# Pick weights moved from the token lists to the residual addition, with a reordered head on TensorE and half of the first one-hots on ScalarE

## The diff under test

Three things are done. The pick weights leave the lists: the list matrix has NB columns instead of 2 NB, the output eviction is a plain copy, and the results are weighted where they are added to x, tile by tile. In stage 0, ScalarE builds pieces 2 and 3 of the one-hots as Relu(1 - |low - lane|). In the head TensorE computes the ranks before the second QKV product and the list before the last two groups' transposes and scores and the last two QKV products; the exponentials of the attention's features move to other slots, in four blocks instead of two (two instead of four pairs stay in the head), and the Gelu table is loaded in the head. The diff, with the shape changes that follow from it cut:

```diff
...
@@ -54,8 +55,8 @@
 RESULTS_ADD_AT = (5, 6, 8, 9)
 STORE_AT = (13, 14, 15, 16)
 QKV_FROM = 4
-FEATURES_AT = (0, 1, 2, 3, 12, 13) + tuple(range(15, 35, 2))
-EXP_AT = {7: range(4, 10), 20: range(10, 16)}
+FEATURES_AT = (0, 1, 4, 5, 6, 7, 8, 9, 10, 12, 13, 14, 16, 18, 20, 22)
+EXP_AT = {3: range(2, 6), 6: range(6, 9), 9: range(9, 13), 12: range(13, 16)}
 O_SCALES_AT = (LAG + 21, LAG + 37)
 O_NORM_AT = (LAG + 22, LAG + 39)
 O_NORM_TILES = (4, 2)
...
@@ -607,15 +601,17 @@
             def list_chunk(s, k):
 
                 hot, pick = one_hots(s)
-                out = bank[(M_BANK, 7)[s // 2]][:, 0:2 * NB]
+                out = bank[(M_BANK, 7)[s // 2]][:, 0:NB]
                 pe.wait_ge(list_built, CHUNKS * s + k + 1)
+                if s == 0 and k >= ACT_HOT:
+                    pe.wait_ge(hot_built, k - ACT_HOT + 1)
                 if k == 0:
                     pe.wait_ge(ranks_read, s + 1)
                     if s >= 2:
                         pe.wait_ge(proj_ready, (s - 1) * HG)
                     after(pe, list_read, s)
                 for i in range(k * PIECE, (k + 1) * PIECE):
-                    ins = mm(out, hot[:, i * P:(i + 1) * P], pick[:, i * 2 * NB:(i + 1) * 2 * NB], start=(i == 0),
+                    ins = mm(out, hot[:, i * P:(i + 1) * P], pick[:, i * NB:(i + 1) * NB], start=(i == 0),
                              stop=(i == 2 * HT - 1))
                 if k == CHUNKS - 1:
                     ins.then_inc(list_psum, 1)
...
@@ -864,15 +860,26 @@
                 for g in gru_outs(slot, 0):
                     gru_out(g)
 
-            scores(0)
+            for g in range(HG + 1):
+                if g < HG:
+                    to_channels(0, g)
+                if g > 0:
+                    score(g - 1)
             to_qkv(0)
+            ranks(0)
             to_qkv(1)
-            ranks(0)
-            scores(1)
+            to_channels(0, HG)
+            to_channels(0, HG + 1)
+            score(HG)
+            score(HG + 1)
+            for k in range(CHUNKS):
+                list_chunk(0, k)
+            to_channels(0, HG + 2)
+            to_channels(0, HG + 3)
+            score(HG + 2)
+            score(HG + 3)
             to_qkv(2)
             to_qkv(3)
-            for k in range(CHUNKS):
-                list_chunk(0, k)
             pe.wait_ge(score_read, 2)
             pe.wait_ge(dw_in, 16)
             ffn(0)
...
@@ -939,15 +946,31 @@
             fn(idle[:], idle[:], ACT.Tanh)
             for t in range(HT + 1, NT, 2):
                 normalise(0, t)
+            def one_hot(k):
+
+                hot, pick = one_hots(0)
+                act.wait_ge(low_ready, 1)
+                for i in range(k * PIECE, (k + 1) * PIECE):
+                    ins = fn(hot[:, i * P:(i + 1) * P], lane[:], ACT.Abs, bias=low[:, i:i + 1], scale=-1.0)
+                ins.then_inc(hot_far, 1)
+                mine = hot[:, k * PIECE * P:(k + 1) * PIECE * P]
+                act.wait_ge(hot_far, k - ACT_HOT + 1)
+                fn(mine, mine, ACT.Relu, bias=ones[:, 0:1], scale=-1.0).then_inc(hot_built, 1)
+
             evict_qkv(0)
             evict_qkv(1)
             gap(0)
-            for g in range(HG, B):
-                evict_xT(0, g)
+            evict_xT(0, HG)
+            evict_xT(0, HG + 1)
+            for k in range(ACT_HOT, CHUNKS):
+                one_hot(k)
+            for u in range(2):
+                exponentials(u)
+            fn(idle[:], idle[:], ACT.Gelu)
+            evict_xT(0, HG + 2)
+            evict_xT(0, HG + 3)
             evict_qkv(2)
             evict_qkv(3)
-            for u in range(QKV_FROM):
-                exponentials(u)
 
             def evict_q(g):
                 act.wait_ge(qT_psum, g + 1)
...
@@ -988,10 +1011,7 @@
                 if n >= NYB:
                     act.wait_ge(y_out[n % NYB], 16 * (n // NYB))
                 src = bank[X_BANK][:, 3 * P:4 * P] if n < NX else bank[Y_BANK][:, (n % 2) * P:(n % 2 + 1) * P]
-                s, b = divmod(n, NB)
-                if b == 0:
-                    act.wait_ge(list_read, s + 1)
-                fn(yb[n % NYB], src, ACT.Identity, scale=slot_wgt[s % 2][:, b:b + 1]).then_inc(y_ready, 1)
+                fn(yb[n % NYB], src, ACT.Copy).then_inc(y_ready, 1)
 
             def gelu(n):
                 if n < N0:
...
@@ -1061,7 +1081,6 @@
 
             def ffn(s):
                 first, behind = s * NB, BEHIND[s]
-                fn(idle[:], idle[:], ACT.Gelu)
                 evict_x(first)
                 evict_x(first + 1)
                 for b in range(NB + behind):
...
@@ -1227,10 +1246,6 @@
                 yield v.tensor_tensor(out=scan, in0=scan, in1=before, op=ALU.add)
                 yield v.tensor_tensor(out=dest.rearrange("p (e t) -> p e t", e=E), in0=ends,
                                       in1=r8[4][:].unsqueeze(2).to_broadcast([P, E, HT]), op=ALU.add)
-                dve.wait_ge(gap_tanh, s + 1)
-                w0, w1 = wgt[s % 2][:, 0:HT], wgt[s % 2][:, HT:2 * HT]
-                c.add(v.tensor_scalar(w0, rs[5][:], -0.5, 0.5, ALU.mult, ALU.add))
-                c.add(v.tensor_scalar(w1, rs[5][:], 0.5, 0.5, ALU.mult, ALU.add))
                 for k, oh in enumerate((oh1, oh2)):
                     yield v.tensor_tensor(out=three(cand), in0=three(oh),
                                           in1=dest.rearrange("p (e t) -> p t e", e=E), op=ALU.mult)
...
@@ -1244,8 +1259,12 @@
                                       in1=r8[2][0:1, :].unsqueeze(1).to_broadcast([1, NB, E]), op=ALU.is_ge)
                 yield v.tensor_reduce(out=bexf[:], in_=three(cmpb), axis=AX.X, op=ALU.add)
                 v.tensor_scalar(bex[s][:], bexf[:], float(E - 1), None, ALU.min).then_inc(blocks_ready, 1)
+                dve.wait_ge(gap_tanh, s + 1)
+                c.add(v.tensor_scalar(w0, rs[5][:], -0.5, 0.5, ALU.mult, ALU.add))
+                c.add(v.tensor_scalar(w1, rs[5][:], 0.5, 0.5, ALU.mult, ALU.add))
                 if s >= 2:
                     after(dve, combT_psum, s - 2)
+                    c.wait()
                     yield v.tensor_tensor(out=three(eq_), in0=three(oh1), in1=w0.unsqueeze(2).to_broadcast([P, HT, E]),
                                           op=ALU.mult)
                     yield v.tensor_tensor(out=three(cand), in0=three(oh2), in1=w1.unsqueeze(2).to_broadcast([P, HT, E]),
...
@@ -1268,19 +1287,21 @@
                 yield v.tensor_copy(dsti[0][:], dst[:])
                 yield v.tensor_scalar(dsti[1][:], dsti[0][:], sh, sh, ALU.logical_shift_right, ALU.logical_shift_left)
                 yield v.tensor_copy(base[:], dsti[1][:])
-                yield v.tensor_tensor(out=low[:], in0=dst[:], in1=base[:], op=ALU.subtract)
+                c.wait()
+                v.tensor_tensor(out=low[:], in0=dst[:], in1=base[:], op=ALU.subtract).then_inc(low_ready, 1)
                 yield v.scalar_tensor_tensor(out=away[:], in0=token_row[:], scalar=float(s % 2 * HT * P), in1=dst[:], op0=ALU.add,
                                              op1=ALU.subtract)
                 for k in range(CHUNKS):
                     mine = slice(k * PIECE, (k + 1) * PIECE)
-                    at, to = pick[:, mine, 0:NB], pick[:, mine, NB:2 * NB]
-                    yield v.tensor_tensor(out=to, in0=block_at[:].unsqueeze(1).to_broadcast([P, PIECE, NB]),
+                    at = pick[:, mine, :]
+                    yield v.tensor_tensor(out=at, in0=block_at[:].unsqueeze(1).to_broadcast([P, PIECE, NB]),
                                           in1=per_token(base[:, mine], NB), op=ALU.is_equal)
-                    yield v.tensor_tensor(out=at, in0=to, in1=per_token(away[:, mine], NB), op=ALU.mult)
-                    yield v.tensor_tensor(out=to, in0=to, in1=per_token(wgt[s % 2][:, mine], NB), op=ALU.mult)
                     c.wait()
-                    ins = v.tensor_tensor(out=hot[:, mine, :], in0=lane[:].unsqueeze(1).to_broadcast([P, PIECE, P]),
-                                          in1=per_token(low[:, mine], P), op=ALU.is_equal)
+                    ins = v.tensor_tensor(out=at, in0=at, in1=per_token(away[:, mine], NB), op=ALU.mult)
+                    if s > 0 or k < ACT_HOT:
+                        c.link(ins)
+                        ins = v.tensor_tensor(out=hot[:, mine, :], in0=lane[:].unsqueeze(1).to_broadcast([P, PIECE, P]),
+                                              in1=per_token(low[:, mine], P), op=ALU.is_equal)
                     ins.then_inc(list_built, 1)
                     yield True
 
...
@@ -1354,8 +1374,8 @@
             advance(places(0))
             advance(build_list(0))
             advance(experts(0))
+            advance(read_list(0))
             read_scores(1)
-            advance(read_list(0))
 
             def router_norm():
                 c.link(v.tensor_tensor(out=rank[0:E, 0:D], in0=sim[:], in1=sim[:], op=ALU.mult))
...
@@ -1484,9 +1504,16 @@
                 else:
```

(21 more changed lines are left out.)

## The program it belongs to

```python
xn = layernorm(x)
x = x + linear_attention(xn) + experts_0(xn)     # 16 heads, causal; gate, up and down products
xn = layernorm(x)
x = x + min_gru_two_layers(xn) + experts_1(xn)   # W1, gelu, W2, with biases

# experts: the two best scores of a token choose, their softmax weighs
topw, sel = top_k(scores, 2); topw = topw / sum(topw)
out[t] = topw[t, 0] * expert[sel[t, 0]](xn[t]) + topw[t, 1] * expert[sel[t, 1]](xn[t])
```

## Baseline

| | |
|---|---|
| median of 3 runs | 726.07 us (723.97 to 734.76) |
| profiled execution | 734.63 us, span 732.8 us |
| busy in the span | TensorE 630.0, its weight loads 540.9, VectorE 496.6, GpSimd 391.6, ScalarE 285.0 us |
| chain that ended last | TensorE 61%, VectorE 15%, issue 8%, DMA 7%, GpSimd 4%, ScalarE 3% |
| granted TensorE clock | 0.952 of full, mean |

### Profiler output for the unedited kernel

How to read it: one execution, slowest core, us unless ns; L and a number is a source line. 1 busy time by engine, 2 the same in 40 slices (tenths; PEclk the granted TensorE clock), 3 DMA queues, 4 the chain that set the end, 5 groups by cost and what they waited for, 6 DMA issues and landing times.

```text
span 732.8 us, 14935 instructions
## 1 busy us (share of the span) xinstructions
PE 630.0 (86%) x4379; PEld 540.9 (74%) x4379; DVE 496.6 (68%) x1050; ACT 285.0 (39%) x686; POOL 391.6 (53%) x374
## 2 busy tenths in 40 slices
PE   1995989799999979999799999888988988988870
PEld 1784879687787857779699988677878866777770
DVE  5681877788989997997837767677568346742223
ACT  3430352225222223323374455524543446634330
POOL 5403433756676644655346545367666645667751
PEclk9977999999999989999999999999989989999995
DMA  7506443344333332845687543554633436454416
GB/s 203 196 5 221 143 140 108 117 113 133 111 113 108 112 105 76 224 136 150 193 274 211 150 141 101 148 162 146 189 117 123 130 111 191 141 161 143 145 52 179
DMA packets 69738, 104.81 MB, mean 143 GB/s; under 512 B 9464, under 2 KB 43552, under 8 KB 69536
## 3 DMA queue, kind: packets, MB, share of 16 engines
q1 hardware_dynamic: 57744, 82.39, 38.1%
q0 software_dynamic: 9984, 20.47, 9.1%
q10 hardware_dynamic: 1936, 1.01, 0.6%
HBM read 87.32 MB, written 16.52 MB: 142 GB/s over the span
## 4 chain that ended last, share of the span: by engine, by line
PE 61%; DVE 15%; issue 8%; DMA 7%; POOL 4%; ACT 3%; DVEq 1%; SPq 1%; ACTq 0%; POOLq 0%
PE ps L768 13%; PE ps L791 12%; PE ps L775 8%; PE ps L632 7%; DMA fsc<-sorted_tokens,tokens 5%; PE ps L618 4%; PE ps L594 3%; POOL results L524 3%; PE ps L750 2%; PE ps L836 2%; PE ps L837 2%; POOL fsc L517 2%; PE ps L574 2%; DVE fsc L1579 2%; DVE scr L1371 1%
## 5 line engine op out<-in xcount | busy, mean ns | idle before, releaser
L524 POOL DMA_INDIRECT results<-fsc,rows x156 | 160.4, 1028 | 229.5 <-ACT fsc L994 213.3
L517 POOL DMA_INDIRECT fsc<-sorted_tokens,tokens x156 | 163.0, 1045 | 75.9 <-issue 45.3
L768 PE MATMUL ps<-fsc,wsb 128*128 128x128 f32 x1248 | 171.5, 281 | 0.2
L768 PEld LDWEIGHTS ps<-fsc,wsb 128*128 128x128 f32 x1248 | 154.8, 195 | 7.9 <-issue 5.6
L1579 DVE TENSOR_TENSOR fsc<-ps,b1T 128x512 f32<-128x512 f32 x78 | 53.7, 689 | 111.0 <-PE ps L768 105.6
L791 PE MATMUL ps<-big,fsc 128*128 x624 | 87.8, 285 | 11.1 <-issue 6.5
L1004 ACT ACTIVATE fsc<-fsc 128x512 f32<-128x512 f32 x78 | 49.2, 630 | 115.7 <-DVE fsc L1579 114.2
L994 ACT ACTIVATE fsc<-ps,slot_wgt 128x128 f32<-128x128 f32 x156 | 56.1, 359 | 97.2 <-PE ps L791 97.2
L983 ACT ACTIVATE fsc<-ps 128x128 f32<-128x128 f32 x156 | 42.8, 274 | 128.4 <-PE ps L750 128.0
L775 PE MATMUL ps<-fsc,wsb 128*128 128x128 f32 x624 | 84.3, 279 | 8.3 <-DVE fsc L1574 8.3
L1574 DVE TENSOR_TENSOR fsc<-ps,fsc 128x512 f32<-128x512 f32 x78 | 53.7, 688 | 55.2 <-PE ps L775 51.2
(11 more groups left out here) (224 smaller groups left out, 841.3 us busy)
## 6 DMA issues: line engine op xcount, KB each, us to landing
wsb<-in_gu SPq DMA_DIRECT2D x78, 512.0 KB, 3.7
wsb<-in_w SPq DMA_DIRECT2D x78, 256.0 KB, 3.0
big<-results SPq DMA_DIRECT2D x24, 256.0 KB, 4.9
sorted_tokens<-xn SPq DMA_DIRECT2D x16, 256.0 KB, 2.5
fsc<-sorted_tokens,tokens POOLq DMA_INDIRECT x156, 2.9
results<-fsc,rows POOLq DMA_INDIRECT x156, 2.7
x<-in_x SPq DMA_DIRECT2D x4, 512.0 KB, 7.8
dw<-in_dw SPq DMA_DIRECT2D x1, 2048.0 KB, 8.4
```

What stands on the lines that cost most here:

```text
L517: pool.indirect_dma_start(xg[n % NXG], None, stores[s % 2], bass.IndirectOffsetOnAxis(ap=tokens[s % 2][:, b:b + 1].bitcast(u32), axis=0))\
L524: pool.indirect_dma_start(res_d, bass.IndirectOffsetOnAxis(ap=rows[n // NB % 2][:, n % NB:n % NB + 1].bitcast(u32), axis=0), yb[n % NYB], ...
L768: ins = mm(bank[at][:, cols(fc)], ws[n % NWS][:, cols(fc)], xgT[n % NXT], start=True, stop=True)
```

## Expected

The head's path was taken to end on TensorE, fed by ScalarE, VectorE and the lists. 726 less 8 in the head, plus 1 at the end, less about 1 for evictions: 718 us, 8 times in 10 between 711 and 727.

## On the chip

Change in run time: +1.5%.

The kernel after takes 738.39 us (median of 4 runs, 737.75 to 740.15) against 728.04 us (median of 4, 723.97 to 734.76) before: the ratio is 1.0149 with a 95% interval of 1.0106 to 1.0193. In all later comparisons its median stayed between 729 and 732 us.

What follows compares the result with a forecast made beforehand.

Steps and rivals of the forecast that it cites:

- the 8 us forecast in the head: Stage 0 head: QKV, transposes and scores fill the gather's latency; first expert product near 59 us instead of 66.5, 8 us less.
- The additions: Weighted residual additions, eight on 128 columns instead of two on 512: about 1 us more at the end, elsewhere cancelled.
- the shorter list builds: Outside the end of the kernel, shorter builds of the lists were to cancel the cost of the weighted additions.
- The ranks: Head: ranks come right after the first QKV product, so VectorE starts about 2.6 us earlier.
- ScalarE's last piece: Head: ScalarE needs about 4.3 us for each of two one-hot pieces from near 37.4 us; last at about 46.2 us.
- the 52 us that the prediction allowed: Head: the list ends at 48 us, or at 52 us if TensorE stays at its low clock.
- half the columns gain nothing "by themselves": Head: list products have half the columns but as many weight loads, which set their 0.116 us each, so no gain.
- That a gain in the head reaches the end: Whole kernel: the sum took the head's 8 us in full off the total of 726 us.
- The exponentials: After the head: two blocks of six become four of three or four; about 6 us before, 6 to 7 us after.
- The shorter evictions: Evictions of the expert outputs become shorter: about 1 us less in the total.

## Afterwards

### Why the prediction was wrong

The forecast was 718 us, 8 us less in the head and next to nothing elsewhere. The kernel took 738.4 us against 728 us. The main cause is the weighted residual addition, cut into 128-column instructions on VectorE: with each group's eight additions replaced by two of 512 columns with a constant weight (which leaves the pick weights out), and all else of the change kept, the kernel took 731.5 us, a ratio to the kernel before of 1.0043 instead of 1.0149. That accounts for some 7 of the 10 us lost against the kernel before. With the weights moved alone, in the old order, the kernel took 739.2 us. The other half of the miss is the 8 us forecast in the head, which did not reach the end.

**The additions: mis-sized, and wrongly set off.** The prediction gave them 1 us at the end and said that elsewhere they cancel with the shorter list builds. One of 128 columns starts 0.281 us after the last on average ((2.31 - 0.345) / 7, with 0.345 us for a single one), one of 512 columns 0.72 us. A group therefore costs 0.9 us more, 14 us over sixteen groups. From the traces of before and after, 2.1 us of it lie at the end (6.86 us of additions and waits became 8.99), 2.5 us in the slots of stage 2 that hold additions, 1.5 us in those of stage 3 and none in stage 1: 6.1 us. The kernel with whole groups took 6.4 us less than the change at the same three places, and about 7 us less in all. In those slots VectorE also has the next product's input to make, and TensorE waits for it: in stage 2 for 2.2 us, where before it waited 0.5 us (and 1.8 us more for gathered tokens). The forecast saving would have come in other slots, where the lists are built. In those of stages 1 and 2 TensorE waited for nothing before (407.3 to 434 and 558.7 to 571 us), so a shorter build had nothing to give back, and nothing cancels. Not all of the 6.1 us can be seen as loss in the two traces, whose spans differ by 3.1 us only: the kernel after was quicker elsewhere in stage 2, and the traced run of the kernel before was near the longest of its runs. By the Trainium skill ("VectorE: DVE Perf Modes", section "The TRN2 errata — SBUF-src ops pay a fixed extra latency per instruction") an instruction that reads SBUF pays a fixed latency, which a single large tile pays once and many small tiles pay each. The trace agrees: a quarter of the columns takes 39% of the start-to-start time (0.281 of 0.72 us). How much of this is the operand with one weight per row, which the small instructions also have, is not separated.

**The head: the forecast gain came, for everything but TensorE.** The ranks were 2.5 us earlier (2.6 forecast) and ScalarE's last piece was ready at 44.5 us (46.2 forecast). The list products then took 13.9 us at a granted clock of 0.50, worse than the 52 us that the prediction allowed for their end at the low clock (53.7 us; twice the 7.4 us of before, from their start at 39.9 us, would have made it 54.7), and the clock stayed low until 61.5 us, in the QKV products behind them. The step that failed is that half the columns gain nothing "by themselves": they also lost the clock. In the old order, directly behind QKV products, 64 products of 39 columns fell from 0.95 to 0.50 on the way and took 10.5 us, where 78 columns had kept 1.00 and taken 7.3 us. So the first expert product started at 67.7 us instead of 66.6, where 59 had been forecast. Of the 8 us forecast, 1.3 us were there at the first eviction of an expert output (73.8 against 75.1 us), and none at the first of stage 1 (298.6 us in both).

**That a gain in the head reaches the end.** This step failed as well. With the two QKV products put back before the list, the first expert product came at 63.2 us, 4.5 us earlier than after, and the kernel still took 737.9 us. The lead was gone by the end of stage 0: 2.9 of the 3.3 us that were left at block 23 went in blocks 24 and 36, whose same instructions TensorE ran at a granted 0.82 and 0.74, where the change had 1.00 and 0.86 (9.35 instead of 7.66 us, and 13.13 instead of 11.90). Each of the two blocks holds a wait of TensorE for VectorE, of 2.0 and 4.7 us and as long in both kernels; why the clock differs behind it stays open.

**The exponentials: about right, as far as is shown.** Six to seven us were forecast for four blocks, where two had cost about six. None of the four left a low clock behind it. From the first eviction of stage 0 to its last the kernel took 215.3 us after and 213.9 before, 1.3 us more. That stretch holds more than the exponentials, so it bears the forecast out only in part: the building of the next stage's list lies in it too, which the change packs into fewer slots, two pieces to a slot, as a side effect. With it spread out again, the stretch from the first eviction to that of block 23 took 121.0 us instead of 125.3 (123.9 before).

**The shorter evictions** (0.28 us instead of 0.37) were given 1 us; no run shows it.

What stays open: with whole-group additions the ratio is 1.0043 (0.9998 to 1.0088), so the reordered head, ScalarE's half and the moved exponentials together gain nothing that can be measured, and may lose some. The kernel with all one-hots on VectorE (743.1 us, ratio 1.0177) and the one with the list building spread out again (743.0 us, 1.0186) had medians above that of the change, with intervals of their ratios that overlap its own; why was not followed up.

### What to carry to other kernels

Moving a per-row factor from a place with slack to the last addition also cuts that addition, since each tile has its own factor: count instructions before elements, and price a quarter of the columns at the trace's start-to-start time, not at a quarter. Time saved on an engine in some slots does not pay for time spent in others; name the slot and what waits there. A narrower matmul that is bound by its weight loads is no faster, and here it lost TensorE's clock as well.

### What the runs showed of the hardware that was not expected

The narrower list products ran at the low clock for a whole stretch: granted 0.50 for the 13.8 us of the products, against 1.00 with twice the columns and the same 64 weight loads. The idle 2.4 us ahead of them are not needed for it: with the weights moved alone, the products came directly behind QKV products and fell from 0.95 to 0.50 on the way.

VectorE and GpSimd hold each other up. In the timeline after, one product of VectorE (1.35 us elsewhere) lasts 3.47 us beside GpSimd's own:

```profile
196.68 3.47 DVE L328 TENSOR_TENSOR scr<-big 128x1152 f32<-128x1152 f32 x1
196.74 2.19 POOL L328 TENSOR_TENSOR scr<-big 128x1152 f32<-128x1152 f32 x1
```

1.35 and 2.19 us make 3.54: they run one after the other. The Trainium skill ("SBUF — State Buffer", section "Who interferes with whom") says that a VectorE instruction with two SBUF inputs contends with a GpSimd one that reads SBUF, for a port pair that is an exclusive lock. The trace agrees. Block 24 of stage 0 took 7.66 us after (its eviction is at 206.8 us) and 5.41 before; before, 6.95 us went to block 28, where another product of VectorE (0.69 us elsewhere) met GpSimd's:

```profile
218.28 3.16 DVE L1407 TENSOR_TENSOR scr<-scr,den 128x512 f32<-128x512 f32 x1
218.69 2.19 POOL L327 TENSOR_TENSOR scr<-big 128x1152 f32<-128x1152 f32 x1
```

Which block is hit goes with the kernel's schedule and not with when the stage starts: all five traces with the new slots for the exponentials have the long product in block 24, also the one whose first eviction came 3.4 us earlier, and both traces of the kernel before have it in block 28, as has the kernel with the weights moved alone, whose first eviction came 4.0 us earlier than before. What it costs differs: 7.66 us where the granted clock stayed at 1.00, 9.3 to 9.4 us in the four other traces, where it was 0.82.
